# Two gather loops on GpSimd: an added wait before one gather in four, and the waits for sums taken out

### Which function is being tuned?

```python
def _L0_gnn_ref(x, edge_index, edge_attr, u, batch, W1, b1, W2, b2):
    src, dst = edge_index[0], edge_index[1]
    u_per_node = u[batch]
    all_feat = jnp.concatenate([x[dst], x[src], edge_attr, u_per_node[dst]], axis=-1)
    msg = jax.nn.relu(all_feat @ W1 + b1)
    agg = jax.ops.segment_sum(msg, dst, num_segments=x.shape[0])
    node_in = jnp.concatenate([x, agg, u_per_node], axis=-1)
    return jax.nn.relu(node_in @ W2 + b2)

def _L1_gnn_ref(h, fc_weight, attn_weight, src, dst, etype):
    Z = jnp.einsum('ni,rio->nro', h, fc_weight)
    z_s, z_d = Z[src, etype], Z[dst, etype]
    aw = attn_weight[etype, :, 0]
    e = jax.nn.relu(jnp.sum(jnp.concatenate([z_s, z_d], axis=1) * aw, axis=1))
    m = jax.ops.segment_max(e, dst, num_segments=N)
    ex = jnp.exp(e - m[dst])
    denom = jax.ops.segment_sum(ex, dst, num_segments=N)
    return jax.ops.segment_sum((ex / denom[dst])[:, None] * z_s, dst, num_segments=N)

x = _layernorm(x + _L0_gnn_ref(x, ...))
x = _layernorm(x + _L1_gnn_ref(x, ...))
```

### Which lines change?

The waits for sums of the third, fifth and seventh gather of a step are taken out in both loops. From step 2 on, the first and the fifth gather of each step get one more wait, ahead of the others, on `landed` for a count that GpSimd has itself made in an earlier step. The other gathers have the wait on `written` alone, apart from those for `free` and `used` at the first of a step.

```diff
-def gathers(e, A, ring, table, idx, s_g, landed, used, summed, written, free={}):
+def gathers(e, A, ring, table, idx, s_g, landed, used, written, free={}):
...
     for t in range(NT):
         s, j = divmod(t, O)
+        pause = s >= 2 and t % 4 == 0
+        if pause:
+            e.wait_ge(landed, s - 1)
         if t:
             e.wait_ge(written, t)
         if s in free and j == 0:
             e.wait_ge(*free[s])
         if s >= RT and j == 0:
             e.wait_ge(used, s - RT + BEHIND + 1)
-
-        if s >= RT and j in (2, 4, 6):
-            e.wait_ge(summed, O * (s - RT + BEHIND - 1) + j)
         e.indirect_dma_start(out=ring[:, place(t), :], out_offset=None, in_=table[:, :],
                              in_offset=bass.IndirectOffsetOnAxis(ap=idx[:, t:t + 1], axis=0), engine_sem=written).then_inc(s_g[s % len(s_g)], 16)
...
-            gathers(e, A, ring, A.Btab, idx, s_g, S["landed"], S["full"], S["acc"], S["written"], {XT0 // O: (T["a"], len(CHUNKS))})
+            gathers(e, A, ring, A.Btab, idx, s_g, S["landed"], S["full"], S["written"], {XT0 // O: (T["a"], len(CHUNKS))})
...
-            gathers(e, A, ring, A.Ztab, idx, s_g, S["landed"], S["s"], S["acc"], S["written"])
+            gathers(e, A, ring, A.Ztab, idx, s_g, S["landed"], S["s"], S["written"])
```

### Where does the old version spend its time?

The page is one execution under the profiler, slowest core; times in us unless marked ns, Lnnn a source line. Parts: engine busy times, 40 slices in busy tenths (PEclk is TensorE's granted clock), DMA queues, the critical chain, the costliest instruction groups (busy, mean ns, idle before and its releaser), DMA issues. The chain is left out here.

```text
span 4247.8 us, 72828 instructions
## 1 busy us (share of the span) xinstructions
PE 3211.6 (76%) x17849; PEld 2851.6 (67%) x17849; DVE 2970.1 (70%) x9486; ACT 1278.2 (30%) x4181; POOL 3042.1 (72%) x3265
## 2 busy tenths in 40 slices
PE   6877677677677777777857777787888888788885
PEld 6766666666666666666636666676777777777774
DVE  6876676677677777777656666676767777767677
ACT  3000000000000000000234445454545555555555
POOL 5777777777777777777257777777777777777773
PEclk6555555555555555555675555555555555555555
DMA  5322222222222222222362222222222222222221
GB/s 185 102 70 70 59 70 70 59 71 70 70 70 62 69 70 71 70 70 61 127 229 48 58 58 48 58 58 48 58 58 58 58 57 50 58 58 58 58 49 36
DMA packets 172553, 300.26 MB, mean 71 GB/s; under 512 B 71719, under 2 KB 78235, under 8 KB 158844
## 3 DMA queue, kind: packets, MB, share of 16 engines
q0 software_dynamic: 100032, 105.03, 14.0%
q1 hardware_dynamic: 43526, 104.29, 6.6%
q10 hardware_dynamic: 28598, 86.26, 5.9%
HBM read 260.36 MB, written 34.99 MB: 70 GB/s over the span
## 5 line engine op out<-in xcount | busy, mean ns | idle before, releaser
L455 POOL DMA_INDIRECT ring<-Btab,idx x1563 | 1497.4, 958 | 526.3 <-DMA ring<-Btab,idx 417.1
L455 POOL DMA_INDIRECT ring<-Ztab,idx x1563 | 1479.3, 946 | 506.6 <-DMA ring<-Ztab,idx 403.3
L1354 PE MATMUL p_s<-ring,ohx 128*128 x3328 | 806.1, 420 | 159.7 <-issue 155.8
L1354 PEld LDWEIGHTS p_s<-ring,ohx 128*128 128x128 f32 x3328 | 734.3, 325 | 180.0 <-issue 180.0
L738 PE MATMUL p_s<-msg,oh 128*128 128x64 f32 x3328 | 756.6, 422 | 52.2 <-ACT msg L632 49.1
L738 PEld LDWEIGHTS p_s<-msg,oh 128*128 128x128 f32 x3328 | 726.1, 330 | 103.6 <-issue 103.6
L725 PE MATMUL p_m<-A,oht 128*128 x1664 | 435.5, 364 | 440.6 <-DVE full L860 432.4
L632 ACT ACTIVATE msg<-p_t 128x512 f32<-128x512 f32 x208 | 124.2, 597 | 1838.4 <-DVE p_t L866 1825.3
L730 PE MATMUL p_m<-W1c,eaT 65*128 65x128 f32 x1664 | 573.5, 448 | 26.7 <-DMA eaT<-in_eaT_in 26.7
L725 PEld LDWEIGHTS p_m<-A,oht 128*128 128x128 bf16 x1664 | 231.9, 139 | 519.6 <-issue 473.8
L1412 DVE TENSOR_REDUCE mslot<-p_x 128x8 f32<-128x1024 f32 x208 | 254.5, 1224 | 465.9 <-PE p_x L1339 464.5
(11 more groups left out here) (212 smaller groups left out, 3044.0 us busy)
## 6 DMA issues: line engine op xcount, KB each, us to landing
drow<-drow_d SPq DMA_DIRECT2D x53, 1024.0 KB, 4.7
drow<-drow_d ACTq DMA_DIRECT2D x51, 1024.0 KB, 5.1
eaT<-in_eaT_in ACTq DMA_DIRECT2D x208, 128.0 KB
Ztab<-Z_stage SPq DMA_DIRECT2D x49, 536.0 KB, 5.5
ring<-Btab,idx POOLq DMA_INDIRECT x1563
ring<-Ztab,idx POOLq DMA_INDIRECT x1563
xTB<-in_xTB_in SPq DMA_DIRECT2D x7, 448.0 KB, 7.6
Btab<-B_stage SPq DMA_DIRECT2D x7, 448.0 KB, 6.5
```

The source lines that it names most:

```text
L455: e.indirect_dma_start(out=ring[:, place(t), :], out_offset=None, in_=table[:, :], in_offset=bass.IndirectOffsetOnAxis(ap=idx[:, t:t + 1], ...
L1354: last = e.matmul(pS[s % 2][h][:, j % 4, :], OHx[:, s % 2, j, :], ring[:, bass.ds(t, 1), 0:D + 1], start=True, stop=True)
```

### How fast was the old version?

| | |
|---|---|
| median of 3 runs | 4251.26 us (4249.69 to 4251.55) |
| profiled execution, own time | 4249.52 us |
| its span | 4247.8 us |
| mean granted clock of TensorE | 0.52 |
| PE busy | 3211.6 us (76%) |
| DVE busy | 2970.1 us (70%) |
| ACT busy | 1278.2 us (30%) |
| POOL busy | 3042.1 us (72%) x3265 |
| queue of the gathers, share of 16 DMA engines | 14.0% |

### What was predicted before the run?

The prediction took GpSimd issuing gathers to bound both loops. With 0 us for the changed waits and about 3 us off for fewer idle stretches, 4251 - 3 = 4248 us, range 4230 to 4257 us.

### Did it help?

New time over old: 1.079, so slower.

The changed kernel took 4586.7 us (median) against 4251.0 us: a ratio of 1.079, 95% interval [1.078, 1.0802], slower by 336 us. The profiled executions say the same: spans of 4584.4 and 4247.8 us, 336.6 us apart. One execution of the changed kernel took 6894.2 us and is left out of the ratio, as a run in a slow state.

A forecast was written before the change was run, and what follows sets the result against it.

The forecast's parts named there:

- the spacing of gathers on GpSimd is the price: Both loops: GpSimd issuing gathers sets the pace, 0.94 us of work and 0.30 us between, about 1.25 us.
- the waits for sums cost nothing: Gathers whose idle time ends with a sum: 0.31 and 0.33 us, the ordinary gap, so no visible cost.
- The step that failed: Both loops: whether a gather carries the wait for its neighbour's descriptors does not matter, 0 us for 3126 gathers.
- the upper bound of 4257 us: Whole kernel: top of the predicted range, 4230 to 4257 us.
- The small term: Both loops: one in thirteen of 28 idle stretches of 1.62 us goes with fewer instructions, about 3 us saved.
- The way to the slower side: Gathers carrying their wait hold the sequencer, the long stretches double: 4288 us; chance 0.16 for slower by over 0.2%.

### Why was the prediction wrong?

**The main cause of the slowdown.** In the changed kernel 387 gathers of each loop have the wait for their neighbour's descriptors (`written`) in an event, a separate instruction ahead of the gather, which ends just when the gather could start. Each of them then starts 0.75 us after its neighbour's end instead of 0.30 us: in the trace the event ends 0.05 us after the neighbour, and the gather starts 0.70 us behind the event. Gathers on GpSimd bound both loops, so 774 x 0.45 = 349 us lie on the path; less 13 us of shorter gathers that is the 336 us measured (4251.0 to 4586.7 us). With the added wait written behind the wait on `written` instead of ahead of it, so that the gather carries `written` again, the kernel took 4250.6 us. With nothing changed in the kernel before but the order of the wait on `written` and the wait for sums, it took 4696.9 us: 1034 gathers at 0.45 us.

**What was right.** The prediction said that the spacing of gathers on GpSimd is the price in both loops, and that the readers of the gathered data only wait. That held: the gathers' own idle and busy time account for the 336 us. It also said that the waits for sums cost nothing; with them taken out alone the kernel took 4251.2 us against 4252.0 us for the kernel before on the same chip. But the rows that it read this from, gaps that end with a sum (0.31 and 0.33 us), did not show it: 394 of these 406 gaps stand before the second, fourth and sixth gathers of a step, which wait for no sum.

**The step that failed.** The prediction put 0 us on the path for all 3126 gathers: it did not seem to matter whether a gather carries the wait for its neighbour's descriptors, because the gap was 0.30 us early, where there was one wait, and 0.30 us later, where some gathers had two. That compared one case with itself. In the built program every gather of the kernel before carries `written`, and the event ahead of some holds the wait for sums, which came true early: ahead of the gather at 551.46 us that event passed at 550.05 us, before the gather ahead had started at 550.21 us. The case of the change, `written` in the event, stood in no row of the trace before. It cost 0.45 us for each of 774 gathers in place of 0 us. The trace before did hold the price of a late event, in four gathers behind a late wait for data (gaps of 0.48 to 1.00 us; three started 0.70 to 0.73 us behind their event, one 0.99 us); with `written`, which comes true only at the end of the gather ahead, every such event is late. Without a row for the case of the change, the upper bound of 4257 us had no ground.

**The small term.** The prediction took 3 us off because GpSimd would have fewer instructions and so fewer idle stretches of 1.62 us. These do not follow the number of instructions: there are 32 of them in the two loops before and 32 after, although the built program has 607 events of GpSimd fewer, and 32 with 1034 events fewer. They stand before the same gathers in every run, one in 96 (the 114th, the 210th and so on of each loop). After the change nearly all are 1.86 us.

**The way to the slower side.** The prediction named 4288 us for it, with the right suspect (how a gather gets its wait) and the wrong sign and mechanism: gathers that carry their wait were to hold the queue up and double the long stretches, and events to relieve it. It is the late event that costs.

**How far the mechanism is shown.** An event ahead of one gather in four on the same semaphore for one count less gave 4253.4 us, so an event costs nothing if it ends early enough; there it ended, as a rule, before the gather ahead had started. How the 0.70 us from the event to the gather divides into fetching, decoding and starting, no run here shows. The Trainium skill, on its page "Perfetto Trace Analysis", section "DMA Instruction — SWDGE (GPSIMD)", says that a DMA instruction of GpSimd is decoded and pushed into a wait queue, where it waits for its semaphores while the sequencer goes on; by its section "Sequencer-only Instruction (DRAIN, etc)" an instruction of the sequencer alone waits in the sequencer, which decodes the next one only afterwards. If the events are of that kind, a late one exposes the decoding of the gather behind it, and the trace agrees: 0.75 us between gathers with a late event, 0.30 us where the event ended early.

### What carries over to other kernels?

On a queue like this one, of gathers on GpSimd whose pace bounds the kernel, the wait that comes true last belongs on the instruction itself, and only waits that are long since true belong in events ahead of it; look in the built program which is which, since here the order of two lines of source decided it, at 0.45 us for each instruction. Equal gaps before instructions with one and with two waits say nothing on a wait that the event has not held. The profile's name for what ended a gap can belong to the event of the next instruction, so take from the program which instruction waits for what. A change that alters only waits can cost 8% on such a queue, so find out for each wait when it comes true before giving it 0 us.

### What did the runs show of the hardware that was not expected?

- A gather on GpSimd started 0.30 us after the end of the gather ahead or 0.70 to 0.73 us after the end of its last event (about 0.99 us for one in a hundred of those behind a late event), whichever was later. An event that ended 0.5 us or more before the end of the gather ahead added nothing to the gap (4250.6 and 4253.4 us for the two kernels with such events); one that ended with it added 0.45 us (774 of them: 349 us; 1034 of them: 462 us).
- An idle stretch of 1.62 us came exactly every 96 gathers, before the same gathers in all six kernels and whatever the number of events between them (32 in the two loops; 1.86 us in the changed kernel). What it is, no run here shows.
- Gathers that take over 1.03 us instead of 0.94 us became rarer when the pace changed: 124 before and 36 after (the busy time fell by 13 us), 28 with the order of two waits turned round, and 116 to 119 in the three runs that kept the old pace. What lengthens them was not tried.
